# Routing by groups of eight batches, the first rows sent within the attention, the experts' weights split one expert ahead

## The chip, the cores and the metric

The kernel runs on one core of a Trainium2 chip. The metric is device time in microseconds (us) of one launch, smaller is better. The core's engines work side by side and wait for each other by semaphores: PE (TensorE, matmuls), DVE (VectorE), ACT (ScalarE), POOL (GpSimd) and SP (SyncE, which here only issues DMAs). POOL also issues the indirect DMAs, which scatter rows by a list of row numbers.

## The reference

One transformer block with attention and a mixture of experts side by side, over 32 batches of 512 tokens of 256 channels:

```python
x = L0_attn_x                                   # (32, 512, 256)
xn = _layernorm(x, axis=-1)
x = x + attention(xn) + experts(xn)             # 16 heads of 16, causal, ALiBi
# experts: E = 8, hidden 1024, top 2, capacity 80 of each batch
probs = softmax(x @ Wr); topk_probs, topk_experts = top_k(probs, 2)
pos = exclusive running count of the tokens of a batch that chose this expert
keep = pos < 80
h = relu(buf @ W1[e] + b1[e]); y = h @ W2[e] + b2[e]
out = sum over the 2 choices of keep * prob * y[token's slot]
```

## The kernel before

It has three stages, each ended by a barrier of all engines.

**Attention** (`attention_phase`). 32 turns, one for each batch. A turn has 24 points (`POINTS`, k = 0 to 23), three for each of eight pairs of heads. At a point PE makes scores (L943, `units`) and, four pairs ahead, the products whose row maxima DVE takes (L920 and L926, then L613, `maxima`); ACT exponentiates (L778, `probs`), POOL masks (L502). PE may start a point's products only when DVE has taken the maxima of the point before (`m_done`). Other work hangs on fixed points: DVE's `between(i, k)` does statistics of batch i + 2 at k = 5, 6, 9, 10, a first guess of 1/sqrt (`guess`) at 10, and scales x at 14 to 17 (`scale_x`, L582), which needs POOL's `root(i + 2)` (16 small dependent operations, L466 to L473, behind the masks of group 1). Turns 1 to 29 are one hardware loop (`Fori`, its branch is L320); turns 0, 30 and 31 are written out. At point 4 DVE keeps the router's `logits`.

**Routing** (`routing_phase`). DVE routes all 32 batches at once (tiles of 128 x 1024) in some 41 dependent steps; PE counts by a triangular matrix; meanwhile the weights of the 8 experts come through a ring of three tiles of 1 MB, are scaled and rounded to float16 by ACT (L1182, high part), and DVE makes the low part (L1236, w1s and w2s). POOL then sends the rows of batches 0 to 7 into `slots`: for each batch one load `xg`, two copies and 8 indirect DMAs (L1088).

**Experts** (`expert_phase`). 32 steps: four groups of eight batches, eight experts each; step n is expert n % 8 of group n // 8. A step is two halves of four units. In a unit PE makes `up` (12 matmuls L1497 into `ps_h`) and `down` (15 matmuls L1510 into `ps_o`); ACT takes ReLU (L1442), DVE the low part (L1455), and once a step DVE keeps the block's output (`keep_y`, L1465 and L1469, into `yo`), which POOL adds to `out` by five indirect DMAs (L1408) in the next step. After these POOL sends the rows of the next group: 2, 2, 1, 1, 1, 1 batches in the group's first six steps (`SENT_AT`). SP loads for each step the rows of batches to be sent (`senders.load`), then the transposed block `xb` (L1385), then, behind a wait for POOL's adds of an earlier block (`added`), `meta` (L1389). All this stands in one queue in this order.

Of the kernel before, what the change touches and what calls it, by code (L numbers as in the profile page):

```python
# [15 lines left out]
F32 = mybir.dt.float32  # L16
# [25 lines left out]
NOWHERE = 2.0 ** 20  # L42
EPS = 1e-5
# [46 lines left out]
def attention_phase(nc, top, x, waT, wpT, wr, w1, w2, c_krows, c_ident, c_ident32, c_maskT, c_blank, xhl_dram, out,  # L90
                    qk_dram, slots, logits, scales):
# [9 lines left out]
    with ExitStack() as ctx:  # L101
# [49 lines left out]
        w_share = sb("w_share", [P, 2, SHARE], F32)  # L151
        blank = sb("blank", [P, GT, ROW], F16)
# [17 lines left out]
        with nc.Block() as block:  # L170
# [73 lines left out]
            @block.gpsimd  # L244
            def _(pool):
                pool.memset(v_ones[:], 1.0)
                pool.memset(blank[:], 0.0)
                pool.wait_ge(s_amax, 3)
                pool.partition_all_reduce(scales[:, V_A:V_R + 1], scales[:, M_A:M_R + 1], P, RMAX).then_inc(s_all, 1)
# [53 lines left out]
        blank_stored = sem("blank_stored")  # L303

# [12 lines left out]
        def run_turns(eng, turn):  # L317

            turn(0, first=True)
            with eng.Fori(1, NB - 2) as i:  # L320
                turn(i)
            turn(NB - 2, norm=False)
            turn(NB - 1, norm=False, front=False)

# [18 lines left out]
        with nc.Block() as block:  # L343
            @block.sync
            def _(sp):
# [65 lines left out]
                def turn(i, first=False, norm=True, front=True):  # L411
                    if not first:
                        stack_qk(i, 3)
# [37 lines left out]
                load_res(NB - 1)  # L451
                store_acc(NB - 1)
# [5 lines left out]
            def _(pool):  # L458
# [67 lines left out]
                def turn(i, first=False, norm=True, front=True):  # L526
# [4 lines left out]
                    mask(i, 0, 2)  # L531
                    if not first:
                        split_y(i - 1)
                    masks(i, 1)
                    if norm:
                        root(i + 2)
                    masks(i, 2)
                    if norm:
                        split_x(i + 2)
                    masks(i, 3)  # L540

# [7 lines left out]
            def _(dve):  # L549
# [107 lines left out]
                def evacuate(i, k, first, front):  # L657

                    if front:
# [18 lines left out]

                def between(i, k, norm):

# [7 lines left out]
                    if k in (21, 22):  # L688

                        n = (21, 22).index(k)  # L690
                        if n == 0:
                            dve.wait_ge(w_landed, 32 * (i + 1))
                        dve.tensor_reduce(w_amax[:, n:n + 1], w_share[:, n], AX.X, ALU.max, apply_absolute_value=True
                                          ).then_inc(w_seen, 1)
                    if k == 23:
                        dve.wait_ge(w_seen, 2 * (i + 1))
                        dve.tensor_tensor(scales[:, M_1:M_2 + 1], scales[:, M_1:M_2 + 1], w_amax[:], ALU.max)
# [37 lines left out]
            def _(act):  # L735
# [68 lines left out]
                def turn(i, first=False, norm=True, front=True):  # L804
                    for k in range(POINTS):
                        evacuate(i, k, first, norm, front)
# [15 lines left out]
            def _(pe):  # L822
# [183 lines left out]
                def turn(i, first=False, norm=True, front=True):  # L1006
                    for k in range(POINTS):
# [19 lines left out]
                        piece(i, k, first, norm, front)  # L1027

# [29 lines left out]

class Senders:
# [3 lines left out]
    def __init__(self, nc, top, xhl_dram, slots, xg, gates, tokens, row_of):  # L1063
        self.xhl_dram, self.slots, self.xg = xhl_dram, slots, xg
        self.gates, self.tokens, self.row_of = gates, tokens, row_of
# [10 lines left out]
    def complete(self, pool, b):  # L1076
        at = self.xg[:, b % 2]
        if b >= 2:
            pool.wait_ge(self.scattered[b % 2], 2 * NT * 16 * (b // 2))
        pool.tensor_copy(at[:, :, ROW_GATES:ROW_TOKEN].bitcast(F32), self.gates[:, b]).then_inc(self.row_made, 1)  # L1080
# [5 lines left out]
    def scatter(self, pool, b, n):  # L1086
        k, j = n % 2, n // 2
        pool.indirect_dma_start(self.slots.bitcast(U32), bass.IndirectOffsetOnAxis(ap=self.row_of[:, k, b, j:j + 1], axis=0),  # L1088
                                self.xg[:, b % 2, j].bitcast(U32), None, bounds_check=self.slots.shape[0] - 1, oob_is_err=False
                                ).then_inc(self.scattered[b % 2], 16)  # L1090


def routing_phase(nc, top, w1, b1T, w2, b2, c_tri, c_erank, c_slot, c_token, logits, scales, gates, tokens, row_of,
                  w1s, w2s, b1s, b2b, xg, senders):

    NB = logits.shape[1]
    N = NB * NT
    with ExitStack() as ctx:
        def sb(name, shape, dt):
            return ctx.enter_context(nc.sbuf_tensor(name, shape, dt))  # L1100

        def sem(name):
            return top.enter_context(nc.semaphore(name))

        def sc(n):
            return scales[:, n:n + 1]

        RING = 3
        ring = sb("ring", [P, RING, NC * HF], F32)
        tri = sb("tri", [P, 2, P], BF16)  # L1110
        erank = sb("erank", [P, E], F32)
        slot_of = sb("slot_of", [P, NB, E], F32)
        one = sb("one", [P, 4, N], F32)
        pk = sb("pk", [P, 2, N], F32)
        t0 = sb("t0", [P, N, E], F32)
        t1 = sb("t1", [P, N, E], F32)
        oh = sb("oh", [P, 2, N, E], F32)
        taken = sb("taken", [P, NB, NT, E], BF16)
        before = sb("before", [P, NB, NT, E], BF16)
        ps_pos = ctx.enter_context(nc.psum_tensor("ps_pos", [P, N * E], F32))  # L1120

        s_c = sem("r_const")
        s_w = [sem(f"w_ring{n}") for n in range(RING)]
        s_amax = sem("b1_amax")
# [509 lines left out]
```

## Time and profile before

| | |
|---|---|
| median of 3 runs (range) | 2596.81 us (2595.89 to 2601.69) |
| the profiled execution: its time, its span | 2602.87 us, 2600.8 us |
| busy share of the span: PE, DVE, ACT, POOL | 85%, 65%, 60%, 47% |
| instructions | 68403 |
| mean granted clock of PE | 0.95 |

The span is from the first to the last instruction that the profiler saw. The shares are means over three stages that have different limits, so each stage is read by itself. The profiled execution is 6.1 us longer than the median.

### The profile page before, as it was taken

To read this page: it belongs to the slowest core of one execution; us is meant where nothing else is said; L and a number is where in the kernel's file an instruction comes from. 1 tells how busy PE (TensorE), PEld (TensorE's weight loads), DVE (VectorE), ACT (ScalarE), POOL (GpSimd) and SP (SyncE) were. 2 spreads that over 40 slices of the span, in tenths; PEclk is the share of its full clock that TensorE was granted. 3 is DMA by queue.
4 is the path that set the end of the run, shared out by engine and by line. 5 is a ranking of instruction groups with operands and counts; after the bars stand their busy time and mean duration, and the time that the engine had idled before them with its cause. 6 is when DMAs were issued, how large, how long until landed. Compare 5 with 4: busy or idle time off the path is not lost. (4 is left out here: it accounts for less than half of the span.)

```text
span 2600.8 us, 68403 instructions
## 1 busy us (share of the span) xinstructions
PE 2206.8 (85%) x24196; PEld 1428.8 (55%) x24196; DVE 1693.6 (65%) x3075; ACT 1568.4 (60%) x2327; POOL 1231.4 (47%) x1705
## 2 busy tenths in 40 slices
PE   2799999999999999999999810089999899899997
PEld 1355555555555555555555410068777678677885
DVE  3789898999989899999899754224333334233333
ACT  1466766766676666676666711256666566566663
POOL 2244454444444444445444306746556555654323
PEclk9899999999999999999999955599999999899998
DMA  2344444444444444444444324544553554454332
GB/s 84 100 156 133 163 133 159 134 160 131 154 145 139 156 132 160 135 164 131 157 136 150 101 99 158 187 89 91 107 90 81 103 91 82 87 103 70 50 57 32
DMA packets 375085, 311.43 MB, mean 120 GB/s; under 512 B 140715, under 2 KB 354977, under 8 KB 374842
## 3 DMA queue, kind: packets, MB, share of 16 engines
q1 hardware_dynamic: 339652, 266.66, 33.7%
q0 software_dynamic: 35328, 43.33, 9.5%
q8 instruction: 71, 1.16, 0.2%
q14 instruction: 34, 0.28, 0.0%
HBM read 138.33 MB, written 162.79 MB: 116 GB/s over the span
## 5 line engine op out<-in xcount | busy, mean ns | idle before, releaser
L778 ACT ACTIVATE probs<-units,scales 128x1024 f32<-128x1024 f32 (+1 forms) x768 | 736.8, 968 | 242.3 <-PE units L943 205.6
L613 DVE TENSOR_REDUCE maxima<-units 128x2 f32<-128x768 f32 (+3 forms) x1024 | 812.2, 818 | 93.0 <-PE units L926 92.6
L1497 PE MATMUL ps_h<-xb,w1s 128*128 128x320 f16 x3072 | 465.3, 302 | 185.0 <-DMA xb<-slots 184.0
L502 POOL TENSOR_SCALAR_AFFINE_SELECT probs<-probs 128x512 f32<-128x512 f32 x512 | 317.1, 639 | 599.2 <-ACT probs L778 596.6
L1455 DVE TENSOR_TENSOR hs<-relu,hs 128x640 f16<-128x640 f32 x256 | 212.3, 829 | 585.4 <-ACT hs L1442 585.4
L1442 ACT ACTIVATE relu<-ps_h,b1s,scales 128x320 f32<-128x320 f32 x512 | 315.9, 617 | 350.0 <-PE ps_h L1497 349.5
L1497 PEld LDWEIGHTS ps_h<-xb,w1s 128*128 128x128 f16 x3072 | 301.0, 99 | 297.2 <-DMA xb<-slots 188.6
L1510 PE MATMUL ps_o<-w2s,hs 128*128 128x256 f16 x3840 | 462.8, 273 | 0.0
L1510 PEld LDWEIGHTS ps_o<-w2s,hs 128*128 128x128 f16 x3840 | 377.1, 98 | 58.4
L1088 POOL DMA_INDIRECT slots<-xg,row_of x256 | 282.7, 1104 | 218.4 <-DMA xg<-xhl_scratch 136.5
L1408 POOL DMA_INDIRECT out<-yo,meta x160 | 265.1, 1657 | 229.6 <-DVE yo L1469 179.7
L968 PE MATMUL ps_y<-probs,v_ones 128*32 128x512 f32 (+3 forms) x4096 | 331.1, 441 | 6.1 <-DVE y_nrm L636 6.0
L920 PE MATMUL units<-k_st,q_st 51*128 51x384 f16 (+3 forms) x2048 | 286.5, 302 | 49.0 <-ACT probs L778 43.6
L1442 ACT ACTIVATE hs<-ps_h,b1s,scales 128x320 f16<-128x320 f32 x512 | 315.3, 616 | 0.0
L943 PE MATMUL units<-q_st,k_st 53*128 53x512 f16 (+3 forms) x2048 | 275.8, 304 | 4.9 <-DMA q_st<-c_rows 4.1
L926 PEld LDWEIGHTS units<-maskT 64*128 64x128 bf16 x4096 | 183.1, 96 | 79.1 <-issue 1.8
L827 PE MATMUL ps_m<-xT,wa 128*128 128x512 f16 x768 | 193.9, 390 | 20.4 <-DVE xT L589 13.7
L926 PE MATMUL units<-maskT 64*128 64x64 bf16 x4096 | 202.9, 189 | 0.0
L943 PEld LDWEIGHTS units<-q_st,k_st 53*128 53x128 f16 x2048 | 80.9, 93 | 184.3 <-issue 119.9
L968 PEld LDWEIGHTS ps_y<-probs,v_ones 128*32 128x32 f32 x4096 | 112.8, 109 | 118.2 <-issue 84.6
L920 PEld LDWEIGHTS units<-k_st,q_st 51*128 51x128 f16 x2048 | 99.4, 94 | 115.9 <-ACT probs L778 104.7
L751 ACT ACTIVATE qk_rows<-ps_m,scales 128x512 f16<-128x512 f32 x128 | 88.0, 687 | 122.5 <-PE ps_m L827 121.9
(140 smaller groups left out, 2228.5 us busy)
## 6 DMA issues: line engine op xcount, KB each, us to landing
qk_scratch<-qk_rows SPq DMA_DIRECT2D x128, 256.0 KB, 2.2
q_st<-qk_scratch SPq DMA_DIRECT2D x256, 96.0 KB, 2.3
k_st<-qk_scratch SPq DMA_DIRECT2D x256, 96.0 KB, 2.2
slots<-blank SPq DMA_DIRECT2D x32, 680.0 KB, 3.6
xin<-x SPq DMA_DIRECT2D x32, 512.0 KB, 4.2
xhl_scratch<-xhl SPq DMA_DIRECT2D x32, 512.0 KB, 2.7
qk_scratch<-qk_rows SPq DMA_DIRECT2D x128, 128.0 KB, 2.0
w_share<-w SPq DMA_DIRECT2D x64, 256.0 KB, 5.0
```

Of the source, the lines that this page charges most:

```text
L502: pool.affine_select(out=own, in_=own, pattern=[[0, HPG], [1, P]], compare_op=ALU.is_ge, fill=0.0, base=0, channel_multiplier=-1).then_inc ...
L613: last = dve.tensor_reduce(maxima[:, g % 2, :, at_q:at_q + 1].rearrange("p s o -> p (s o)"), units[:, M_SLOT[r], :, at:at + n], AX.X, ALU.max)
L778: act.activation(probs[:, g % 2, 2 * jj:2 * jj + 2, r * T:r * T + size], units[:, S_SLOT[r], :, 0:size], ACT.Exp, scale=sc(S_INV)).then_in ...
L920: pe.matmul(units[:, M_SLOT[r], s, at:at + n], q_st[rows, pr, qt * P:n], k_st[rows, pr, 0:n], start=True, stop=False, skip_group_check=True)
L926: last = pe.matmul(units[:, M_SLOT[r], s, key:key + P // 2], maskT[rows, 0, half], maskT[rows, 1, half, half * (P // 2):(half + 1) * (P // ...
L943: last = pe.matmul(units[:, S_SLOT[r], s, at:at + size], k_st[rows, pr, kt * P:(kt + 1) * P], q_st[rows, pr, kt * P:T], start=True, stop=p ...
L968: last = pe.matmul(ps_y[32 * j:32 * j + 32, kt * P:T], v_ones[:, kt, g * HPG + j, :], probs[:, g % 2, j, P_OFF[kt]:P_OFF[kt] + T - kt * P] ...
L1088: pool.indirect_dma_start(self.slots.bitcast(U32), bass.IndirectOffsetOnAxis(ap=self.row_of[:, k, b, j:j + 1], axis=0), self.xg[:, b % 2, ...
L1408: pool.indirect_dma_start(out_rows, bass.IndirectOffsetOnAxis(ap=meta[:, n % 2, t, at:at + 2].bitcast(I32), axis=0), yo[:, n % 2, t], None ...
L1442: last = act.activation(dst[:, s * HS:(s + 1) * HS], ps_h[:, u % H_BANKS, 0:HS], ACT.Relu, bias=b1s[:, e, m:m + 1], scale=sc(UP_SC))
L1497: last = pe.matmul(ps_h[:, u % H_BANKS, 0:HS], w1s[:, l, c, e, at:at + P], xb[:, n % 2, r, c, s * HS:(s + 1) * HS], start=(i == 0), stop=( ...
L1510: last = pe.matmul(ps_o[:, n % 2, t], hs[:, half, l, k, t * P:(t + 1) * P], w2s[:, r, half * MH + k, e], start=(half == 0 and k == 0 and i ...
```

## The change

- **Routing by groups.** The batches are routed in four groups of eight, on tiles of 128 x 256, as 41 steps of DVE each (class `Routing`). Group 0 is routed in turns 15 to 21 of the attention, group 1 in turns 22 to 28, groups 2 and 3 in the experts' steps 0 to 5 and 8 to 13. The routing stage is gone, with its barrier.
- **Turns 15 to 29 are written out**, the loop runs turns 1 to 14.
- **First rows sent early.** Batches 0 to 7 are sent in turns 22 to 29, one in each, the 8 indirect DMAs in pairs between POOL's masks and its other work.
- **Weights an expert ahead.** The weights come in 32 pieces of 0.5 MB through a ring of three. Expert 0's four pieces are split at the start of the experts' stage, the pieces of expert e + 1 in step e of group 0. Three pieces and the first two blocks of `xb` are loaded before the attention's last store. The weights' scales are made in the last turn.
- **Queues and buffers in the experts' stage.** `meta` has four buffers and is loaded one step ahead, behind `xb`; b2 is loaded by expert (`b2s`); `yo` has one buffer instead of two, and `keep_y` and the scaling are taken in between the low parts; `relu` has three buffers instead of four.

```diff
+EARLY, ROUTED_FROM, SENT_FROM, SENT_EARLY = 15, (15, 22), 22, 8
@@ run_turns
-            with eng.Fori(1, NB - 2) as i:
+            with eng.Fori(1, EARLY) as i:
                 turn(i)
+            for n in range(EARLY, NB - 2):
+                turn(n)
+        ROUTED_AT = ({3: 0, 7: 1, 11: 2, 12: 3, 18: 4, 20: 5, 23: 6}, {3: 7, 7: 8, 11: 9, 12: 10, 18: 11, 20: 12, 23: 13},
...
+        EXPS_AT, COUNT_AT = (0, 9), (3, 12)
@@ SP, attention
+                    if sent(i) is not None:
+                        senders.load(sp, sent(i))
...
                 load_res(NB - 1)
+                for n in range(weights.RING):
+                    weights.load(sp, n)
+                for n in range(2):
+                    blocks.load(sp, n)
                 store_acc(NB - 1)
@@ POOL, attention, turn
                     mask(i, 0, 2)
+                    b = sent(i)
+                    if b is not None:
+                        senders.complete(pool, b)
                     if not first:
                         split_y(i - 1)
                     masks(i, 1)
+                    if b is not None:
+                        senders.scatter(pool, b, 0)
+                        senders.scatter(pool, b, 1)
...
                     if norm:
                         root(i + 2)
+                    if b is not None:
+                        senders.scatter(pool, b, 2)
+                        senders.scatter(pool, b, 3)
                     masks(i, 2)
@@ PE, attention
+                        for h, age in staged(i):
+                            if (age, k) == COUNT_AT:
+                                pe.wait_ge(v_kept, 2 * (i + 1) + 2)
+                                routing.count(pe, h, ps_m[:, 0:GB * NT * E])
+                            if (age, k + 1) == (COUNT_AT[0], Y_TURNED_AT[0]):
+                                pe.wait_ge(routing.made, routing.STEPS * h + routing.COPIED)
@@ the experts' stage
+    METAS, RELUS = 4, 3
@@ SP
-                    if n + 2 < STEPS:
-                        load_slots(n + 2)
+                    at = weights.RING + weights.PIECES * (n + 1)
+                    load_weights(at)
+                    load_block(n + 2)
+                    load_weights(at + 2)
+                    if n + 1 < STEPS:
+                        load_meta(n + 1)
@@ ACT
+                act.activation(b1s[:], b1s[:], ACT.Copy, scale=sc(H_POW)).then_inc(b1_scaled, 1)
+                for n in range(weights.PIECES):
+                    high(n)
@@ DVE
-                def keep_y(n):
+                def keep_y(n, t):
+                    if t == 0:
+                        dve.wait_ge(b2_landed[n % 2], 16 * (n // 2 + 1))
+                        dve.wait_ge(added, GT * 16 * n)
...
                     for k in range(MH):
                         low_h(n, 1, k)
-                    if n + 1 < STEPS:
-                        for k in range(MH):
+                        if n:
+                            for t in range(2 * k, min(2 * k + 2, GT)):
+                                keep_y(n - 1, t)
+                            for t in range(max(2 * k - 2, 0), min(2 * k, GT)):
+                                scale_y(n - 1, t)
+                        if k in (1, 2) and piece_at(n, k - 1):
+                            low(piece_at(n, k - 1))
@@ PE
+                        if n < E:
+                            pe.wait_ge(weights.low_made, weights.PIECES * n + NC)
```

**DVE, points 7 to 12 of a turn.** Before, in the loop (`c_hl` is made of the maxima, `y_nrm` belongs to the batch before, `mv` and `rstd` to the guess):

```order
L607 REGISTER_ALU
L613 TENSOR_REDUCE maxima<-units 128x2
L623 TENSOR_SCALAR c_hl<-maxima 128x2x8
L625 ISA
L626 SCALAR_TENSOR_TENSOR c_hl<-maxima,c_hl 128x2x8
L607 ISA
L613 TENSOR_REDUCE maxima<-units 128x2 x2
L631 REGISTER_ALU
L634 RECIPROCAL y_rec<-ps_y 128x16
L636 SCALAR_TENSOR_TENSOR y_nrm<-ps_y,scales,y_rec 128x4x64
```

and now, in turn 15, at the same place (`one` and `t` are the routing's tiles):

```order
L670 TENSOR_REDUCE maxima<-units 128x2
L680 TENSOR_SCALAR c_hl<-maxima 128x2x8
L683 SCALAR_TENSOR_TENSOR c_hl<-maxima,c_hl 128x2x8
L1240 TENSOR_REDUCE one<-t 128x32
L670 TENSOR_REDUCE maxima<-units 128x2 x2
L1242 RECIPROCAL one<-one 128x32
L691 RECIPROCAL y_rec<-ps_y 128x16
L693 SCALAR_TENSOR_TENSOR y_nrm<-ps_y,scales,y_rec 128x4x64
```

Two steps of the routing now stand ahead of the maxima of point 12 and the normalising of point 13; the register and wait instructions of the loop are gone.

**POOL, a turn that sends a batch** (turn 22). Before, between the split of y and the masks of group 2, came the masks of group 1 and then the root at once. Now:

```order
L531 CAST y_hl<-y_nrm 128x1024
L533 TENSOR_TENSOR y_hl<-y_nrm,y_hl 128x1024
L541 AFFINE_SELECT probs<-probs 128x4x128 x4
L1336 DMA slots<-xg,row_of 20480x272 x2
L505 TENSOR_TENSOR rstd<-rstd 128x4
L507 TENSOR_TENSOR rstd<-rstd 128x4
L510 TENSOR_SCALAR rstd<-rstd 128x4
L512 TENSOR_TENSOR rstd<-rstd 128x4
```

The root, on which DVE's `scale_x` waits, now stands behind two indirect DMAs.

**DVE, a first half of a step that splits weights** (step 1; the low part of a piece is L1568). Before, the five keeps, the five scalings and then the low parts of four units stood in a row:

```order
L1465 SCALAR_TENSOR_TENSOR yo<-ps_o,scales,b2b 128x256 x5
L1469 TENSOR_SCALAR yo<-yo,meta 128x256 x5
L1455 TENSOR_TENSOR hs<-relu,hs 128x640 x8
```

and now:

```order
L1583 SCALAR_TENSOR_TENSOR yo<-ps_o,scales,b2s 128x256 x2
L1574 TENSOR_TENSOR hs<-relu,hs 128x640
L1583 SCALAR_TENSOR_TENSOR yo<-ps_o,scales,b2s 128x256 x2
L1591 TENSOR_SCALAR yo<-yo,meta 128x256 x2
L1568 SCALAR_TENSOR_TENSOR w1s<-ring,scales,w1s 128x1024
L1574 TENSOR_TENSOR hs<-relu,hs 128x640
L1583 SCALAR_TENSOR_TENSOR yo<-ps_o,scales,b2s 128x256
L1591 TENSOR_SCALAR yo<-yo,meta 128x256 x2
L1568 SCALAR_TENSOR_TENSOR w1s<-ring,scales,w1s 128x1024
L1574 TENSOR_TENSOR hs<-relu,hs 128x640
```

The scaled rows, which POOL's adds wait for, come spread over the half instead of at its start, and the second piece of w1 is split behind the third unit.

## Rows read from the trace of the kernel before

**Rows 1.** The page, PE in 40 slices of the span (tenths).

```profile
PE   2799999999999999999999810089999899899997
```

**Rows 2.** Stretches: loop turn, turn 30, between attention and experts, expert step.

```profile
core 0: us, PE busy (x) PEld busy (x) DVE busy (x) ACT busy (x) POOL busy (x), PEclk, DMA share, GB/s
1021.30:1065.76 44.46, 41.89 (x541) 23.30 (x540) 40.28 (x76) 30.66 (x41) 20.51 (x38) 1.00 0.45 146
1421.43:1464.15 42.72, 40.96 (x539) 22.62 (x540) 35.87 (x62) 30.14 (x40) 14.18 (x20) 1.00 0.42 131
1514.65:1698.17 183.52, 1.87 (x4) 0.43 (x5) 80.90 (x74) 33.52 (x18) 94.26 (x84) 0.51 0.47 158
2400.00:2426.14 26.14, 26.14 (x219) 21.13 (x217) 9.84 (x18) 17.17 (x33) 8.84 (x5) 1.00 0.41 61
```

**Rows 3.** DVE in time: the attention's last instruction, the routing's first.

```profile
1513.90 0.75 DVE L653 SCALAR_TENSOR_TENSOR acc<-ps_m,scales,x_res 128x512 f32<-128x512 f32 x1 [1.58 <-PE ps_m L827]
1517.32 1.22 DVE L1208 TENSOR_REDUCE one<-logits 128x128 f32<-128x1024 f32 x1 [2.67 <-PEq L343]
```

**Rows 4.** PE in time: first down, the longest wait but one, last run of downs.

```profile
1710.58 1.80 PE L1510 MATMUL ps_o<-w2s,hs 128*128 128x256 f16 x15
...
2024.45 3.12 PE L1497 MATMUL ps_h<-xb,w1s 128*128 128x320 f16 x12 [9.95 <-DMA xb<-slots]
...
2573.44 8.35 PE L1510 MATMUL ps_o<-w2s,hs 128*128 128x256 f16 x75
```

**Rows 5.** ACT in time: the experts' first ReLU.

```profile
1699.99 0.62 ACT L1442 ACTIVATE relu<-ps_h,b1s,scales 128x320 f32<-128x320 f32 x1 [24.80 <-PE ps_h L1497]
```

**Rows 6.** The weights' ring: instructions (ns minimum/median/maximum).

```profile
L1182 ACT ACTIVATE w1s<-ring,scales x8: 2001/2001/2002, 1529.0 to 1613.8; 128x2048 f16<-128x2048 f32 x8
L1236 DVE SCALAR_TENSOR_TENSOR w1s<-ring,scales,w1s x8: 2344/2351/2352, 1569.3 to 1615.8; 128x2048 f16<-128x2048 f32 x8
```

**Rows 7.** The page, DMA issues: count, KB each, median us to landing.

```profile
xin<-x SPq DMA_DIRECT2D x32, 512.0 KB, 4.2
```

**Rows 8.** DVE in time, points 14 and 15 of a loop turn.

```profile
1049.18 0.41 DVE L582 TENSOR_SCALAR xs<-xin,mv,rstd 128x256 f32<-128x256 f32 x1
1050.17 1.29 DVE L613 TENSOR_REDUCE maxima<-units 128x2 f32<-128x768 f32 x2 [0.58 <-PE units L926]
```

**Rows 9.** POOL in time, the same turn: first and last of the root.

```profile
1044.10 0.20 POOL L466 TENSOR_TENSOR rstd<-rstd 128x4 f32<-128x4 f32 x1
...
1048.60 0.20 POOL L473 TENSOR_TENSOR rstd<-rstd 128x4 f32<-128x4 f32 x1
```

**Rows 10.** PE in time: first q product of loop turn 29, of turn 30.

```profile
1378.11 1.45 PE L827 MATMUL ps_m<-xT,wa 128*128 128x512 f16 x6 [0.39 <-DVE xT L589]
...
1422.21 1.45 PE L827 MATMUL ps_m<-xT,wa 128*128 128x512 f16 x6
```

**Rows 11.** POOL and DVE in time, the routing stage's first sends.

```profile
1577.68 0.98 POOL L1088 DMA_INDIRECT slots<-xg,row_of  x1 [0.30 <-issue]
1578.74 2.35 DVE L1236 SCALAR_TENSOR_TENSOR w1s<-ring,scales,w1s 128x2048 f16<-128x2048 f32 x1 [2.54 <-ACT w1s L1182]
1578.97 2.97 POOL L1088 DMA_INDIRECT slots<-xg,row_of  x1 [0.30 <-issue]
```

**Rows 12.** The chain that ended last, one step of the experts (start, us, what).

```profile
1807.53 1.70 POOL out L1408
...
1815.09 3.72 DMA out<-yo,meta
1819.26 3.95 DMA xg<-xhl_scratch
...
1835.08 1.56 POOL out L1408
```

**Rows 13.** DVE in time, a steady step: low part, five keeps.

```profile
2405.16 0.82 DVE L1455 TENSOR_TENSOR hs<-relu,hs 128x640 f16<-128x640 f32 x1 [2.44 <-ACT hs L1442]
2405.90 2.04 DVE L1465 SCALAR_TENSOR_TENSOR yo<-ps_o,scales,b2b 128x256 f32<-128x256 f32 x5
```

More of the change, by code:

```diff
@@ L151, in attention_phase @@
         w_share = sb("w_share", [P, 2, SHARE], F32)
+        xg = senders.xg
         blank = sb("blank", [P, GT, ROW], F16)
@@ L679, in between @@
                 def between(i, k, norm):
+                    for h, age in staged(i):
+                        if k in ROUTED_AT[age]:
+                            routing.step(dve, h, ROUTED_AT[age][k], None)
                     if norm:
@@ L1326, in expert_phase, with __init__, load @@
-def expert_phase(nc, top, slots, out, scales, w1s, w2s, b1s, b2b, senders):
+                                self.xg[:, b % 2, j].bitcast(U32), None, bounds_check=self.slots.shape[0] - 1,
+                                oob_is_err=False).then_inc(self.scattered[b % 2], 16)
+class Slots:
+    def __init__(self, nc, top, slots, xb, senders):
+        self.slots, self.xb, self.senders = slots, xb, senders
+        self.landed = [top.enter_context(nc.semaphore(f"xb_landed{n}")) for n in range(2)]
+    def load(self, sp, n):
+        if n % E == 0:
+            for scattered in self.senders.scattered:
+                sp.wait_ge(scattered, 2 * NT * 16 * GB // 2 * (n // E + 1))
+        rows = self.slots[n * GS:(n + 1) * GS]
+        for part in range(2):
+            sp.dma_start_transpose(self.xb[:, n % 2, part], rows[:, part * C:(part + 1) * C]
+                                   ).then_inc(self.landed[n % 2], 16)
@@ L1327, in expert_phase @@
+def expert_phase(nc, top, slots, out, b2, scales, w1s, w2s, b1s, routing, senders, blocks, weights):
     NQ = slots.shape[0] // (E * GS)
@@ L1425, in _, with high @@
             def _(act):
+                def high(n):
+                    dst, src, power = high_of(n, 0)
+                    act.wait_ge(weights.landed[n % weights.RING], 16 * (n // weights.RING + 1))
+                    act.activation(dst, src, ACT.Copy, scale=sc(power)).then_inc(weights.high_made, 1)
                 def hidden(n, half):
@@ L1524, in _ @@
                         down(n, 0, k)
+                    if n % E == COUNT_AT and stage_at(n) is not None:
+                        pe.wait_ge(o_kept, GT * n)
+                        routing.count(pe, stage_at(n), counts_in(n))
                     for k in range(MH):
```

594 lines of the change are left out of this document (325 added, 269 removed), and 3 rows, old and new, of the table ROUTED_AT.

## Prediction

> **What bounds the kernel now.** I read the page first for the shape in time [rows 1]: PE is busy nine tenths or more for 22 slices of 65 us, falls to nothing for nearly three, and is full again with small dips. So there are three stages and three questions. The sums of stretches [rows 2] give each its limit. A turn of the attention is 44.46 us, with PE busy 41.89 and DVE 40.28: two engines close to full that wait for each other at every point, so an addition to either can come out as time. Between the stages lie 183.5 us in which PE works 1.87 us: this is routing, sending and the weights, at the end of nothing but latency. A steady step of the experts is 26.14 us with PE busy for all of it, DVE for 9.84, ACT for 17.17, POOL for 8.84. Reading single instructions in time then shows what the steps wait for: the first block's first down starts at 1710.58 and the last run of downs at 2573.44 [rows 4]. Between these stand 31 steps and three units: 31 x 26.14 + 3 x 3.27 (an eighth of a step) = 820.2 us. They took 862.9, so 42.7 us are waits, all on `xb`, one of them 9.95 us.
>
> **Why those waits exist.** In the chain that ended last [rows 12] POOL's first adds of two following blocks start at 1807.53 and 1835.08: 27.6 us for a step with one batch sent, above PE's 26.14, since POOL issues five adds, SP holds its queue until these have landed (3.72), and only then loads `xg` (3.95), on which POOL's sends wait; `xb` stands behind both in SP's queue. In steps with two batches it is worse.
>
> **The change, part by part.** The sum is made on the span, 2600.8 us.
>
> *The hand-over.* Before, from DVE's last instruction of the attention (1513.90 + 0.75 = 1514.65 [rows 3]) to the first down (1710.58): 195.9 us. After: the barrier is still there, 2.7 us [rows 3]. Then ACT and DVE split expert 0's pieces, each half the elements of a row of the ring [rows 6]: 1.0 us high, 1.2 us low. I take 0.4 us for b1 ahead of them, so that the low part of piece 0 is done at 0.4 + 1.0 + 1.2 = 2.6 us. Only then may SP load piece 3 into its tile: 0.5 us of issue (estimate) and 4.2 us, the landing of another 0.5 MB load [rows 7], to 7.3. ACT splits piece 3 before its first ReLU: 8.5 us with a little for semaphores. From the first ReLU (1699.99 [rows 5]) to the first down were 10.6 us, paced by ACT, and this stays. Sum 2.7 + 8.5 + 10.6 = 21.8. The gain is 195.9 - 21.8 = **174.1 us**.
>
> *The waits of the experts.* SP no longer holds `xg` and `xb` behind the adds: `meta` goes last and has four buffers. A step of POOL is then five adds (four take 1807.53 to 1815.09 [rows 12], 1.89 each: 9.4) and per batch 8 DMAs of 0.98 + 0.30 us [rows 11] and some 1.3 for the copies, 11.5. That is 32.4 for two batches and 20.9 for one. Now `yo` has one buffer, so keep_y of block n waits until the adds of block n - 1 have landed. The scaled rows come spread over the half: a unit is 3.27 us, its low part ends 0.8 us behind it (at 4.1, 7.4, 10.6 and 13.9), a keep is 0.4 [rows 13] and a scaling I take at 0.3, so the first two rows are ready at 8 to 9 us of a step, the last at 14.5, and idle POOL ends its adds at 18. In a group's step 0 it sends until 41, 15 into step 1; there adds until 24, sends until 47, 21 into step 2; adds until 30.5, the last landed at 32.3. The keep that waits for it is due at 26.1 + 4.1 = 30.2, and the low part that stands behind the keeps on DVE only at 32.7: nothing reaches PE. From step 3 on POOL catches up by 5 a step. In group 0 the pieces come too: ACT has 26.14 - 17.17 = 9 us idle and gets 4 x 1.0, DVE has 16.3 and gets 4 x 1.2 and seven or so routing steps of 0.4. One place is tight. The low part of the second w1 piece is done at about 13.1 us of a step (third unit's low part at 10.9 behind the first piece's, one keep and two scalings, then 1.2) and the next expert's first up, due at 13.07, waits for it. I take 0.5 us in each of 7 steps, and 2.5 for everything else: 6 us of waits left. The gain is 42.7 - 6 = **36.7 us**.
>
> A rule bears on POOL here. A weight split reads two tensors of SBUF on DVE; when one ran for 2.35 us, the DMA issue beside it took 2.97 instead of 0.98 [rows 11]. The Trainium skill (SBUF - State Buffer, SBUF: two separate sides) says that DVE with two SBUF inputs and GpSimd hold a port pair for the whole instruction and the other blocks. By the rule POOL loses up to 1.2 us to each of four splits a step, 4.8 us; a step with one batch is then 25.7, still under 26.14, and the sum stays while the margin is gone. It speaks against the change all the same, as a rival below takes up.
>
> *The attention's price.* First a gain: at the loop's edge PE waited 0.39 us for DVE's copy of xT and in turn 30, entered without the branch, it did not [rows 10]. 15 edges go, 0.36 us each (first q product minus first q product is 44.10 instead of 44.46): -5.4. Then DVE's steps. A 128 x 256 operation takes 0.41 us [rows 8] and 0.33 net of the overlap with the next; seven a turn are 2.3 us. The bounds: nothing, if all fall into DVE's 4.2 idle us; all of 82 x 0.41 = 34 us, if none does. Turn 30 has 4.4 us less DVE work and is 1.74 shorter [rows 2], of which 0.36 are the edge and some 0.65 transposes left out on PE: 0.7/4.4, a sixth. Adding costs more than removing gives, since points 10 to 14 have no idle DVE time, PE waits for the maxima there, and the steps at 11 and 12 go just there (0.66). With a little for 18 and 20, 1.1 a full turn; 7.1 for turns 15 to 21. The counting makes PE wait for DVE's copy once a group, 1 us together.
>
> *The sends in the turns.* Root now starts behind two DMA issues, 2 x 1.28 = 2.6 us. It ran from 1044.10 to 1048.80 [rows 9] and scale_x began at 1049.18 [rows 8]: just in time. It will end at 1051.4, so DVE stands 2.2 us, of which 0.58 was a wait for PE anyway [rows 8]: 1.6 us a turn. What is queued behind it on DVE are the maxima of point 15, for which PE waits at once. The other six DMAs of a turn have cover: the masks of group 2 are needed by PE four us after they were done, and split_x and the masks of group 3 move by no more than they can. POOL's work becomes 20.5 + 11.5 of 44.5. In turns 22 to 28 the routing steps before point 14 vanish in this wait and only those after cost (0.5): 7 x 2.1 + 1.6 = 16.3. SP's `xg` load stands first in the turn and waits for nothing. Bounds: 0, and 8 x 5.1 = 41 if the DMAs ahead of masks 2 show as well.
>
> Together -5.4 + 7.1 + 1 + 16.3 = **+19 us**.
>
> **Sum.** 2600.8 - 174.1 - 36.7 + 19 = 2409.0 of span. The profiled execution was 2602.87 for this span and 6.1 above the median of 2596.81; the same difference of -191.8 from the median gives **2405 us**. No change means within 0.2% here.
>
> **The rivals.**
> - *The attention pays in full*: 34 for DVE and 41 for POOL, less 5.4, is +70: 2456. For it: the two engines are tight. Against: turn 30's sixth. 0.10, and 0.10 for half of it, 2430.
> - *It pays nothing*, as the steps fill idle time and root gets its slack from PE's: -5.4 alone, 2381. For it: DVE idles 4.2 us a turn. Against: none of that between points 10 and 14. 0.12.
> - *The experts go on waiting*: POOL's port losses and the single `yo` make late adds hold keep_y, low parts and so PE, or the w1 piece is late; waits stay at 42.7, 2442. This is where the skill's rule would decide, with 25.7 of 26.14 us used. 0.15.
> - *Slower*: the ring. Each of the 28 pieces split within steps is loaded only when the piece three before it is finished. If PE waited out each one's whole way, 0.5 + 4.2 + 1.0 + 1.2 = 6.9 us, this would cost 193 us; from 191.8/28 = 6.85 us a piece on, the kernel is slower than before. Against: a piece is ordered 4 units (13 us) ahead. 0.01.
> - *The hand-over stays*, since the first block waits for rows of batch 7 that POOL sends too late. These leave in turn 29, two turns ahead of need, and if it were so the cost is one batch, 11.5 us; at full failure, no change. 0.02, half of it no change.
>
> The forecast has 0.50. The range 2380 to 2445 leaves out the dearest attention and the last two, 0.13 in all. Faster 0.98, same 0.01, slower 0.01.
>
> **What would show it.** Right: first down some 22 us behind the attention's last DVE instruction; turns 15 to 17 of 45.2 us, 23 to 28 of 46.2, with DVE's `xs` (scale_x) waiting 1.5 to 2 us for POOL's `rstd`; PE's waits within the experts under 10 us in all. Wrong: turns 22 to 29 above 48 us; waits of PE for `w1s` in steps 0 to 6, or of DVE `yo` for `out` adds that reach PE; ACT waiting for `ring` within a step.

## The result, and the profile after

The changed kernel takes 2447.08 us (median of 4 runs, 2442.71 to 2448.55) against 2596.35 us of the kernel before beside it (median of 4): a ratio of 0.942, 95% interval 0.940 to 0.944. Timed again in five runs it was 2444.97 us, 0.941 (0.940 to 0.943). It is 6% faster, and it misses the predicted 2405 us by 42 and the upper end of the range by 2. In spans the miss is 32 us (2441.0 against 2409.0). The other 10 come from the spread between executions: the profiled one before lay 6.1 us above its median and that of the changed kernel lies 4.4 below, so that the medians are 149 to 154 us apart and the profiled executions 160. What follows explains the 32 us.

The page of the changed kernel: the span, PE and its granted clock in 40 slices.

```profile
span 2441.0 us, 64946 instructions
PE   2799999999999999998898898599999999999996
PEclk9799999999999999999999999699999999999998
```

The hole of [rows 1] is one slice at 5. But the full slices ahead of it are no longer clean: five of them, all behind 1098 us, stand at 8. The same places by instructions, PE and DVE in time (start, us, instruction, in brackets the idle time before it and what ended it):

```profile
1564.58 0.75 DVE L710 SCALAR_TENSOR_TENSOR acc<-ps_m,scales,x_res 128x512 f32<-128x512 f32 x1 [2.84 <-PE ps_m L937]
```
```profile
1572.05 3.36 PE L1636 MATMUL ps_h<-xb,w1s 128*128 128x320 f16 x12 [7.51 <-DVE w1s L1568]
...
1586.77 0.93 PE L1653 MATMUL ps_o<-w2s,hs 128*128 128x256 f16 x7
...
2413.32 8.35 PE L1653 MATMUL ps_o<-w2s,hs 128*128 128x256 f16 x75
```

- *Hand-over*: the attention ends at 1564.58 + 0.75 = 1565.33, the first down (an x7 here, where the view was cut off) starts at 1586.77: **21.4 us**, predicted 21.8, before 195.9 [rows 3, 4].
- *Experts*: 2413.32 - 1586.77 = 826.5 us, against 820.2 without waits: **6.3 us of waits**, predicted 6, before 42.7.
- *Attention*: its last instruction ends at 1565.33 instead of 1514.65 [rows 3], **50.7 us later where I had 19**. The 32 us that the span misses are all here.

So the attention is taken apart by turns. Stretches of the changed kernel, each from one turn's last DVE step to the next one's: turn 14 (the loop's last), turns 18, 22, 24, 26 and 29, and last everything from turn 30's end to the attention's.

```profile
core 0: us, PE busy (x) PEld busy (x) DVE busy (x) ACT busy (x) POOL busy (x), PEclk, DMA share, GB/s
706.55:750.99 44.44, 41.93 (x543) 23.29 (x540) 40.27 (x76) 30.57 (x41) 20.42 (x38) 1.00 0.45 146
891.00:940.14 49.14, 44.18 (x556) 24.05 (x554) 43.13 (x84) 30.97 (x41) 20.42 (x38) 0.97 0.42 134
1075.50:1124.46 48.96, 43.98 (x553) 24.34 (x552) 44.41 (x84) 31.90 (x42) 27.45 (x47) 0.97 0.55 172
1171.87:1218.81 46.94, 41.23 (x536) 22.84 (x532) 43.19 (x84) 29.88 (x41) 28.43 (x49) 1.00 0.52 164
1267.09:1315.51 48.42, 43.28 (x544) 23.84 (x539) 43.55 (x84) 30.55 (x40) 28.52 (x49) 0.96 0.53 168
1410.78:1457.45 46.67, 41.94 (x542) 23.35 (x540) 41.49 (x77) 30.67 (x41) 28.63 (x49) 1.00 0.52 165
1500.14:1565.33 65.19, 40.03 (x421) 20.63 (x415) 25.66 (x55) 26.12 (x33) 17.57 (x23) 0.80 0.34 95
```

Summed in this way, turns 15 to 21 take 13.3 us more than before (predicted 5.1: 7.1 + 0.5 less seven edges), turns 22 to 29 take 26.3 more (predicted 13.9), turn 30 the same, the last part 65.2 instead of 50.7 (predicted no change); the first turn ends 3.2 earlier. Three things stand out in the rows. DVE is busy 1 to 4 us more. The clock is 0.97 and 0.96 in three turns, where turns 1 to 30 of the kernel before had 1.00. And the last part has PE idle for 25 us.

**DVE's steps beside POOL.** Turn 20, DVE, POOL and PE in time:

```profile
1020.01 1.28 DVE L670 TENSOR_REDUCE maxima<-units 128x2 f32<-128x768 f32 x2
1021.21 1.68 DVE L1290 TENSOR_TENSOR row_of<-one 128x32 int32<-128x32 f32 x1
```
```profile
1020.72 2.13 POOL L524 TENSOR_TENSOR xhl<-xs,xhl 128x1024 f16<-128x1024 f32 x1
```
```profile
1023.72 0.64 PE L1078 MATMUL ps_y<-probs,v_ones 128*32 128x512 f32 x4 [1.43 <-DVE y_nrm L693]
```

The routing step at point 18 works on 128 x 32 elements and takes 1.68 us. It ends at 1022.89, when POOL's subtraction ends (1022.85), and PE waits 1.43 us for what DVE does next. In turns 22 to 29 the victim is a step that was always there, here in turn 24:

```profile
1204.51 2.01 DVE L639 TENSOR_SCALAR xs<-xin,mv,rstd 128x256 f32<-128x256 f32 x1
```
```profile
1203.58 0.97 POOL L1336 DMA_INDIRECT slots<-xg,row_of  x1 [0.30 <-issue]
1204.55 2.45 POOL L541 TENSOR_SCALAR_AFFINE_SELECT probs<-probs 128x512 f32<-128x512 f32 x4
```
```profile
1207.71 0.39 PE L1053 MATMUL units<-q_st,k_st 53*128 53x384 f16 x4 [0.84 <-DVE maxima L670]
...
1209.12 0.39 PE L937 MATMUL ps_m<-wp,yT 128*128 128x256 f16 x2 [0.84 <-DVE acc L710]
```

scale_x took 0.41 us in [rows 8]. POOL's masks now come behind sends and lie beside it: 2.01 us, and PE stands twice. The Trainium skill (SBUF - State Buffer, SBUF: two separate sides) has DVE and GpSimd share one port pair as an "exclusive lock" for the whole instruction, when DVE has two SBUF inputs and the GpSimd instruction reads SBUF, or when DVE is in a mode that uses both of its ports. The row_of step, which has two inputs in SBUF and ends with POOL's, agrees.

Ahead of this, in the same turn, stands the late root. DVE waited 1.63 us for `rstd` before its first xs, and PE then idled in two places where it had not before:

```profile
1203.13 0.28 PE L1053 MATMUL units<-q_st,k_st 53*128 53x256 f16 x2 [0.51 <-DVE maxima L670]
1204.14 1.47 PE L937 MATMUL ps_m<-wp,yT 128*128 128x256 f16 x12 [0.45 <-DVE yT L701]
```

In seven of turns 22 to 29 these two gaps add up to 7.0 us, and the two of 0.84 to 11.8, where the kernel before had one of 0.38. Turn 25, where PE waits 1.70 us for the counting, has of the four only 0.30 for yT.

**The clock.** PE in two stretches of turn 24 and the two that answer to them in turn 26, the second of each pair being project at point 19:

```profile
core 0: us, PE busy (x), PEclk, DMA share, GB/s
1204.50:1209.12 4.62, 2.93 (x40) 1.00 0.43 132
1209.12:1210.53 1.41, 1.41 (x13) 1.00 0.35 117
1299.70:1304.30 4.60, 2.93 (x39) 0.98 0.43 131
1304.30:1306.97 2.67, 2.67 (x12) 0.50 0.38 128
```

The work ahead is the same, with the same gaps. Behind them twelve matmuls take 2.67 us at a granted clock of 0.50 (1.2 GHz) in turn 26; in turn 24 thirteen take 1.41 at 1.00 (2.4 GHz). One such stretch each lies in turns 15, 18, 22, 25, 26 and 28, and two in turn 31, each behind gaps of PE of 0.8 to 3.5 us; a third, longer one begins in turn 31 at 1546.5 and reaches into the hand-over. The kernel before has none in turns 1 to 30 and two in turn 31.

**The last turn.** POOL in time, and PE:

```profile
1519.46 0.63 POOL L541 TENSOR_SCALAR_AFFINE_SELECT probs<-probs 128x512 f32<-128x512 f32 x1 [0.20 <-ACT probs L885]
1526.11 0.38 POOL L582 PARTITION_ALL_REDUCE scales<-scales  x1 [6.02 <-ACT probs L885]
1526.39 2.48 POOL L541 TENSOR_SCALAR_AFFINE_SELECT probs<-probs 128x512 f32<-128x512 f32 x4
...
1545.40 1.04 POOL L531 CAST y_hl<-y_nrm 128x1024 f16<-128x1024 f32 x1 [4.89 <-issue]
1554.00 2.11 POOL L533 TENSOR_TENSOR y_hl<-y_nrm,y_hl 128x1024 f16<-128x1024 f32 x1 [7.56 <-issue]
```
```profile
1556.26 1.01 PE L952 MATMUL ps_m<-ident,y_hl 128*128 128x128 f16 x8 [8.66 <-POOL y_hl L533]
```

The all-reduce is shown as 0.38 us, but 6.02 us stand before it in which POOL does nothing, and 7.56 between the two halves of the last split_y. DVE stood too, since its steps for the powers follow the all-reduce and lie ahead of its copy of yT:

```profile
1526.53 0.60 DVE L745 TENSOR_SCALAR scales<-scales 128x2 f32<-128x2 f32 x1 [5.50 <-POOL scales L582]
```

PE waited 3.50 us for that copy, and 8.66 for the second half of the split.

### The profile page after: what moved, and what is told of

Same layout as the page of the kernel before. It is cut to its first block and busy times, and to the rows that moved or that the text cites. A ratio compares the mean times of both kernels' runs of the same rounds, so it can differ in the third digit from the quotient of the medians.

```text
span 2441.0 us, 64946 instructions
## 1 busy us (share of the span) xinstructions
PE 2213.1 (91%) x24200; PEld 1432.9 (59%) x24200; DVE 1722.5 (71%) x3222; ACT 1568.9 (64%) x2346; POOL 1217.3 (50%) x1705
## 5 line engine op out<-in xcount | busy, mean ns | idle before, releaser
L1336 POOL DMA_INDIRECT slots<-xg,row_of x256 | 274.1, 1071 | 107.9 <-issue 61.3
```

## The experiments

Theory A is the one just read: collisions of DVE with POOL, and the clock that falls behind PE's gaps. Its rival B is the prediction's own picture, in which a step costs its busy time where no cover is. For the last turn, C lays both gaps on the all-reduce, D lays the second on SP's early loads. "Before" is the unchanged kernel, whose single runs beside kernels 1 to 7 and 10 were 2601.7 to 2602.5 us. Kernels 1 to 10 ran once each.

**1. Routing steps off point 18** (changed kernel).

```diff
-({3: 0, 7: 1, 11: 2, 12: 3, 18: 4, 20: 5, 23: 6}, ...
+({3: 0, 7: 1, 11: 2, 12: 3, 20: 4, 21: 5, 23: 6}, ...        # and so in the other full turns
```

> The routing steps that stood behind point 18 of a turn stand behind 20, and those of 20 behind 21; nothing else is changed. Theory A (DVE and POOL get in each other's way at SBUF): a step with two tiles of SBUF at point 18 lies beside POOL's split_x, takes 1.7 us instead of 0.18 and holds up y_nrm, for which PE waits 1.4 to 1.7 us at point 21. Then turns 15, 17, 18 and 20 get shorter by 1.5 us each, 6 us in all, turns 16 and 19 (a step with one tile there) do not move by more than 0.3, and turns 22, 24, 25 and 27 give some 1 us each; span 2431 to 2435. Theory B (DVE has no idle time left, so a step costs its own 0.2 to 0.4 us wherever it stands): no turn moves by more than 0.5 us, span 2440 to 2442.

Span 2434.2. Turns 15, 17, 18 and 20 got 1.7, 1.5, 1.4 and 1.3 us shorter, 16 and 19 moved by 0.0 and 0.2: as A said, turn by turn. The same step of turn 20, now behind point 21:

```profile
1019.41 0.18 DVE L1290 TENSOR_TENSOR row_of<-one 128x32 int32<-128x32 f32 x1
```

0.18 instead of 1.68 us. Turns 22 to 29 together moved by only 0.8 (381.9 to 381.1) where I had expected four, with the low clock in turns 24, 26 and 28. In these turns of the changed kernel the sends push split_x behind point 18, and PE waited no more than 0.4 us for y_nrm: there was nothing to win.

**2. The sends in other gaps of POOL.**

```diff
                         senders.complete(pool, b)
+                        senders.scatter(pool, b, 0)
                     split_y(i - 1)
+                    scatter 1
                     masks(i, 1)
-                    scatter 0, 1
                     root(i + 2)
-                    scatter 2, 3
                     masks(i, 2)
-                    scatter 4, 5
                     split_x(i + 2); masks(i, 3)
-                    scatter 6, 7
+                    scatter 2 to 7
```

> POOL issues a batch's eight DMAs elsewhere in the turn: one ahead of split_y, one behind it, six behind the masks of group 3; none between the masks of group 1 and the end of split_x. Theory A: both the late root (DVE's xs waits 1.6 us) and the masks of group 2, which it moves beside scale_x (a row of 2.01 us instead of 0.41), vanish, and with them +2.5 us at points 17 to 19 and +1.75 at point 20; turns 22 to 29 come to 45.5 us each instead of 47 to 49, span 2420 to 2425. Theory B (POOL's work itself is what the turn cannot take): turns 22 to 29 keep their length within 1 us, as the next turn's masks are late instead; span 2436 to 2441.

Span 2434.1; turns 22 to 29 gave 7.0 us (381.9 to 374.9) of the 18 that A expected (to eight times 45.5). The late points 17 to 20 were gone, but two new waits came. One is again A's: with split_x back in its place the routing steps behind point 18 lay beside it, and in turns 22, 24, 25 and 27 PE waited 1.4 to 1.7 us for y_nrm. The step in turn 24, 0.38 us in the changed kernel:

```profile
1208.69 1.68 DVE L1259 TENSOR_TENSOR before<-before,taken 128x64 bf16<-128x64 bf16 x1
```

The other is PE in turn 24:

```profile
1183.74 0.39 PE L1047 MATMUL units<-q_st,k_st 53*128 53x512 f16 x2 [1.33 <-DMA q_st<-c_rows]
```

Six sends in a row stand at the turn's start, and the small rows of q_st land later at point 6; these waits are 10.9 us in turns 22 to 29, against 0.5 in the changed kernel. I read this as the DMAs' doing, and did not test it apart.

**3 and 4. The powers last; the early loads late.**

```diff
 # 3: powers last
-                    if is_last(i): wait; partition_all_reduce        # ahead of masks(i, 2)
                 run_turns(pool, turn)
                 split_y(NB - 1)
+                wait; partition_all_reduce
 # DVE: power(0) to power(10) behind the last add_input instead of at points 13 to 23
 # 4: loads behind acc
+                store_acc(NB - 1)
                 for n in range(weights.RING): weights.load(sp, n)
                 for n in range(2): blocks.load(sp, n)
-                store_acc(NB - 1)
```

> The all-reduce of the weights' maxima stands behind POOL's last split_y instead of ahead of the last turn's masks of group 2, and DVE's eleven steps for the powers stand at the end of the attention. The last turn now holds 6.0 us of POOL ahead of the all-reduce, for which DVE's power waits 5.5, and 7.6 us of POOL between the two halves of the last split_y. Theory C (the first comes with the all-reduce, the second with what POOL has to fetch again after it): both go, the turn's tail from the last mark to the last acc falls from 65.2 to 52 to 54 us, and the hand-over grows by 2 to 4, since the powers come later; span about 2431. Theory D (the second gap comes from the transfers that SP orders at that time): only the first goes, tail 59 to 61, span 2436 to 2438.

> SP orders the first three pieces of weights and the first two blocks behind the last store of acc instead of ahead of it. Theory D: the 7.6 us between the halves of POOL's last split_y go, the tail from the last mark to the last acc falls from 65.2 to 58 us, while the first down comes some 25 us behind the last acc instead of 21.4, or later; span 2437 or above. Theory C: the 7.6 us stay, the tail stays at 65 and only the hand-over grows; span 2445 to 2455.

With the powers last the final part fell from 65.2 to 52.8 us, both gaps gone; the hand-over became 23.3, span 2431.8. With the loads behind the store the final part stayed at 64.2, the hand-over grew to 30.5, span 2447.4. The two halves of the last split_y in kernel 3, then in kernel 4:

```profile
1543.08 1.04 POOL L531 CAST y_hl<-y_nrm 128x1024 f16<-128x1024 f32 x1 [6.33 <-issue]
1544.20 2.12 POOL L533 TENSOR_TENSOR y_hl<-y_nrm,y_hl 128x1024 f16<-128x1024 f32 x1
1552.52 0.38 POOL L602 PARTITION_ALL_REDUCE scales<-scales  x1 [6.21 <-issue]
```
```profile
1550.81 2.11 POOL L533 TENSOR_TENSOR y_hl<-y_nrm,y_hl 128x1024 f16<-128x1024 f32 x1 [6.88 <-issue]
```

The 6.33 us ahead of the cast are POOL's wait for the last y_nrm; the kernel before has 6.30 there. C holds and D falls: the 7 us before POOL's first TENSOR_TENSOR behind the all-reduce come and go with the all-reduce, not with the loads. Kernel 3 moved DVE's steps for the powers too, so how much of the first 6 us reached PE through them and how much through POOL's late masks is not separated.

**5 to 7. One extra DVE instruction in the kernel before.** The tiles are 128 x 256 elements (32 x 8 in a partition); the expectation gives their size wrongly as 128 x 32, and the 0.2 us that follow from it should read 0.41.

```diff
+                    if k == 18:                                      # 6: k == 20
+                        dve.tensor_tensor(probe[:, 0], probe[:, 1], probe[:, 2], ALU.mult)
+                        # 7, at 18: dve.tensor_reduce(probe[:, 0, :, 0], probe[:, 1], AX.X, ALU.max)
+                        # in each of the three: DVE waits here until it is done
```

> The kernel before, with one DVE product of two SBUF tiles (128 x 32 in float32, into a tile that nobody reads) behind point 18 of each of the 32 turns, and nothing of the change. Theory A: it lies beside POOL's split_x, takes 1.7 us instead of 0.2, and PE waits for y_nrm at point 21: each turn 1.3 to 1.6 us longer, span 42 to 50 us above the kernel before. Theory B: 0.2 to 0.3 us a turn, 6 to 10 us in all.

> The same product behind point 20. Theory A: POOL has finished split_x by then, the product takes 0.2 us and a turn grows by 0 to 0.2 us: 0 to 6 us in all. Theory B: the same 6 to 10 us as behind point 18.

> A tensor_reduce over one tile of the same size (128 x 32 to 128 x 4 values of 8) behind point 18, in place of the product. Theory A: with one input it does not collide, takes 0.2 to 0.4 us and a turn grows by 0.1 to 0.3 us: 3 to 9 us in all. Theory A is wrong if the turns grow by 1.3 us here too; then it is the place and not the two inputs.

Times 2695.2, 2608.3 and 2612.4 us against 2601.7: **+93, +7 and +11**. The product in turn 21 of kernel 5, then POOL beside it and PE behind it:

```profile
1114.86 1.99 DVE L692 TENSOR_TENSOR probe<-probe 128x256 f32<-128x256 f32 x1
```
```profile
1114.44 2.13 POOL L488 TENSOR_TENSOR xhl<-xs,xhl 128x1024 f16<-128x1024 f32 x1
```
```profile
1117.81 0.64 PE L974 MATMUL ps_y<-probs,v_ones 128*32 128x512 f32 x4 [1.87 <-DVE y_nrm L639]
```

At point 20 the median product took 0.416 us and a loop turn stayed at 44.45; the one-tile reduction at 18 took 0.410 and a turn 44.78. So it is neither the busy time nor the place but the pair of inputs at that place. The time of kernel 6 lies within what B expected too, but B had it in each turn, and there it is not: the loop's turns are as before, the last turn is 2.9 us longer, and the rest lies outside the attention. In kernel 7 the turns do pay, 0.33 us each, about the step's busy time as B has it, and its 11 us are above A's 3 to 9. For kernel 5 A had 42 to 50 us and measured was twice that. Turns of 21 and 18 of kernel 5 show why:

```profile
1078.71:1126.56 47.85, 43.42 (x543) 0.96 0.42 140
985.93:1032.32 46.39, 42.00 (x542) 1.00 0.44 140
```

With the clock at 1.00 a turn grows by 1.9 us, the wait. In 19 of turns 2 to 29 the clock also falls behind the wait, and the turn grows by 3.4. The reader may take this as the price list: a wait of 1.9 us, and 1.5 more for the clock.

**8. Ring of two.** `RING, PIECES = 2, 4` in the changed kernel.

> The changed kernel with a ring of two pieces instead of three, so each piece of weights is ordered one piece later. As the prediction has it, a piece is ordered half a step ahead at the least and the way of it is 7 us, so the experts' stage stays within 2 us of 834.9; the hand-over, where pieces 2 and 3 are waited for, grows by 2 to 5 us from 21.4. The rival (PE waits out a part of each piece's way): the stage grows by 28 times 1 to 3 us.

Experts' stage 834.9 us as in the changed kernel, hand-over 23.5, span 2441.2. The ring has margin; the prediction's rival of a slower kernel was far off. By chance turn 18 had no low clock here, with the same instructions and the same waits of PE: 47.56 us instead of 49.14, so that one such stretch costs 1.6.

**9. Root first.** The first two sends of a turn stand behind `root(i + 2)` instead of ahead of it.

> The changed kernel with POOL's first two sends of a turn behind root instead of ahead of it: root ends in time again, while the masks of group 2 are as late as before, since four sends stand between. The prediction's term (DVE's wait for root costs 1.6 us a turn): turns 22 to 29 lose 1.3 to 1.8 us each, 10 to 14 in all. Theory A (what costs is the masks beside scale_x and what the clock then takes): DVE no longer waits for rstd, yet turns 22 to 29 lose less than 6 us in all.

Turns 22 to 29 took 384.9 us, 3.0 *more*, with low clock in all eight. DVE no longer waited for rstd, but the masks now hit another step of turn 24:

```profile
1207.76 1.62 DVE L679 TENSOR_SCALAR c_hl<-maxima 128x16 f16<-128x16 f32 x1
```
```profile
1211.00 0.61 PE L936 MATMUL ps_m<-wp,yT 128*128 128x256 f16 x2 [1.77 <-DVE acc L709]
```

128 x 16 elements, 0.17 us in the changed kernel (L680), take 1.62, and PE stands for 1.77 in one piece. My term for the sends had 10 to 14 us to be won here, and this it refutes: getting rid of DVE's wait made nothing faster. It does not show that the late root costs nothing. PE's two gaps behind it (7.0 us) are gone but for 0.3, and over turns 22 to 29 PE idles 3.2 us less (35.6 instead of 38.8). But the masks, which I had costed at nothing, still hit DVE, and four more low stretches of 1.6 us are 6.4: 6.4 - 3.2 is about the 3.0 us more.

**10 and 11. Everything moved.** The changed kernel with 1 and 3, the table loads ahead of turn 0, PE's wait for the counting behind the scores of point 13, and the sends where POOL idles, three of them singly, then three and two; 11 also has the last turn's weight maxima at points 20 to 23.

```diff
+                    scatter 0; split_y(i - 1); scatter 1; masks(i, 1)
+                    root(i + 2); scatter 2; masks(i, 2)
+                    split_x(i + 2); scatter 3, 4, 5; masks(i, 3); scatter 6, 7
-                    at = (4, 5, 6, 7) if is_last(i) else (21, 22, 23)
+                    at = (21, 22, 23, 20)                            # 11
```

> The changed kernel with every cause that the trace showed moved at once: no routing step behind point 18; the powers and their all-reduce last; the five table loads ahead of turn 0 instead of at turn 15; PE's wait for the counting's copy behind the scores of point 13 instead of ahead of them; a batch's sends one ahead of split_y, one behind it, one behind root, three behind split_x, two behind the masks of group 3. If PE's gaps were what made the granted clock fall to 0.50 (eight such stretches in the changed kernel, 1.7 us each), most of these go too. Theory A and C together: turns 15 to 21 within 1 us of 44.45 on the mean, turns 22 to 29 within 1, the last turn's tail 51 to 53, hand-over 22 to 24; span 2400 to 2412. Theory B: turns 22 to 29 still 46.5 us and more, span 2415 or above.

> As the version with every cause moved, and the last turn's maxima of the weights stand behind its points 20 to 23 again, where DVE has nothing else to do, instead of behind 4 to 7, where PE waited (points 8 and 9 came 2.0 us late, with one stretch of granted clock 0.50). Theory A with the clock: the tail falls from 53.9 to 51 or 52 us and no stretch of clock 0.50 is left in the turns; span 2392 to 2394, time 2388 to 2397, 0.979 to 0.981 of the changed kernel. Theory B: the tail stays at 54, since the steps cost the same wherever they stand.

> The changed kernel itself, timed again on the chip of the next one, so that the two can be compared: 0.942 of the kernel before, 2443 to 2449 us.

Kernel 10 took 2396.8 us, span 2395.0, less than either theory had (A 2400 at the least): turns 15 to 21 1.9 us above before, 22 to 29 3.0 above, final part 53.9, where A had 51 to 53. In kernel 11 the final part is 52.1, span 2395.2, a little above what was expected. Kernel 11, in five runs beside the changed kernel: **2396.89 us, ratio 0.922 (0.920 to 0.924) to before**, against 0.941 (0.940 to 0.943), which makes it 0.980 of the changed kernel (0.977 to 0.982, the two errors added in squares). Turns 18 and 24 of it:

```profile
887.03:932.40 45.37, 42.71 (x562) 23.90 (x560) 41.65 (x84) 31.13 (x41) 20.47 (x38) 1.00 0.46 146
1156.62:1201.31 44.69, 41.18 (x527) 22.69 (x522) 42.06 (x84) 30.04 (x40) 28.55 (x48) 1.00 0.55 169
```

DVE and POOL do all that they did, and turn 18 takes 45.4 instead of 49.1 us, turn 24 44.7 instead of 46.9. None of its turns 1 to 30 has a low stretch of the clock; turn 31 has two at its end, as the kernel before. The attention ends at 1519.5, 4.9 us later than before. The table loads and the counting's wait were never moved alone; that they cost is read from turns 15 (PE waited 1.84 us for the small rows of q_st, with SP's five extra loads ahead in its queue) and 18 (1.70 for DVE's copy), and from kernel 11, where the first wait is gone and the second is 1.04.

**What idle time and clock make together.** For turns 22 to 29: PE's idle time in gaps above 0.15 us, the number of low stretches, and what is left of the length when the idle time and 1.6 us for each low stretch (turn 18 of kernel 8) are taken off.

| kernel | length | PE idle | low stretches | left |
|---|---|---|---|---|
| before | 355.6 | 20.3 | 0 | 335.3 |
| changed | 381.9 | 38.8 | 4 | 336.7 |
| changed, second profile | 382.6 | 43.8 | 1 | 337.2 |
| 1, steps off 18 | 381.1 | 39.9 | 3 | 336.4 |
| 2, sends in gaps | 374.9 | 34.8 | 2 | 336.9 |
| 9, root first | 384.9 | 35.6 | 8 | 336.5 |
| 11 | 358.5 | 21.0 | 0 | 337.5 |

What is left agrees within 1.1 us in all versions of the changed kernel. So of the 26.3 us that these turns grew, 18.5 are idle time of PE, some 6.4 the clock (an estimate, four times 1.6), and 1.4 are left without a cause.

## Why the prediction was wrong, step by step

- **Hand-over, 174.1 us: right.** 21.4 instead of 21.8, and by its parts too: ACT's first ReLU, at 1575.76, comes 10.4 us behind the attention's end (summed 11.2) and the first down 11.0 behind it (summed 10.6).
- **Experts, 36.7 us: right in size, not in content.** 6.3 us. Of the 3.5 for late w1 pieces nothing came. PE's gaps in the steps are three, 3.8 us in all: the counting of groups 2 and 3 waits 1.2 each for DVE's keep, and once 1.4 follow directly behind it; I had only "everything else" for it. The clock fell behind the first, and twelve ups took 3.31 us instead of 1.79. The 42.7 us before were misread too, as "all on `xb`". PE's waits for `xb` there are twelve, 34.6 us in all. Beside them PE worked 11.7 us at a clock of 0.50, some 5.9 us of the other eight (an estimate: half of that time). They went with the waits, so the term came out. The page has 20 slices at nine tenths ahead of the hole and not 22, which no term uses.
- **Loop edges, 5.4: not shown.** PE's wait for xT at point 2 is gone in turns 15, 22 and 29; in nine others, behind a routing step at point 23, it is there again with 0.3 to 0.5 us. Turn 21, written out and with two routing steps only, took 44.15 instead of 44.46. No run moves the edges alone.
- **DVE's steps, 7.1, and counting, 1: the failed step, first part.** Turns 15 to 21 paid 13.3 net instead of 5.1. A step was priced by its busy time times a share exposed. Four of them lay beside POOL's split_x and cost 5.9 in all (experiment 1), the counting some 1.4 a time and not 0.5, and two stretches of low clock 1.6 each. SP's five table loads had no term; in turn 15, where they stand, PE waited 1.84 for q_st.
- **Sends, 16.3: the failed step, second part.** 26.3 net instead of 13.9. The late root was there, as said (DVE waited 1.3 to 2.0 us for rstd in seven turns), and was priced at 12.8 (eight times 1.6) where PE idled 7.0 for it. "The masks of group 2 are needed by PE four us after they were done" was true of PE and left DVE out: beside scale_x they made PE idle 11.8 us, and three of the four low stretches followed on that. The sign that I had named for being wrong, turns above 48 us, came in four of the eight.
- **The last turn, at nothing: the failed step, third part.** It took 14.5 us more, nearly half of the 32. The diff moves the all-reduce into it, and I gave it no price; in the routing stage it had stood behind 18.7 us in which POOL idled anyway.
- **The clock** stood in no term. Six low stretches of some 1.6 us in turns 15 to 30 are 10 us (an estimate). Those of turn 31 are not counted, as the kernel before has two there as well. The number of low stretches differs between executions, and other waits can hide it: on the second profile turns 22 to 29 had one such stretch instead of four and took 382.6 instead of 381.9 us, since PE waited 5.9 us for q_st instead of 0.5.

By its cause the rival that came nearest is "the attention pays": +50.7 us lie between its full price of +70 and the half of it, but its bound counted busy times too, so this is no hit of its picture. In time alone "the experts go on waiting", 2442, is nearest, and nothing of it happened. The rule of the Trainium skill (SBUF - State Buffer, SBUF: two separate sides) was weighed for the experts and not for the attention, where DVE and POOL meet in every turn. In the experts the trace agrees with it, the longest send taking 1.99 us instead of 0.97, but POOL had margin: PE waited for no `xb`.

## What to carry to other kernels

Before moving an instruction of DVE into a full schedule, look at what POOL does in that moment, not only at whether DVE is free: a step of 0.2 us cost 1.7, and one that was shifted on POOL stretched a DVE step that nobody had touched. Price a new gap of the engine at full load by the gap and by the clock that may fall behind it. An instruction whose row is short but always has idle time ahead of it has no known price until it stands on a full queue. And when a fix makes nothing faster, count the idle time that it removed before calling the cause wrong: root first took away 7.0 us of gaps, and a longer gap and the clock took them back.

## What the runs showed of the hardware

- DVE beside POOL: a product of two SBUF tiles took 0.41 us alone and 1.99 beside POOL's subtraction, ending within 0.3 us of it; a reduction of one tile at the same place 0.41. Tensor-scalar steps with one input stretched too, beside POOL's masks (0.41 to 2.01, 0.17 to 1.62).
- In the turns the granted clock fell to 0.50 for a stretch behind PE gaps of 0.8 us (twice) to 2.6 us, but not behind every one, and not in the same turns of two executions. One stretch was worth 1.5 to 1.6 us.
- PARTITION_ALL_REDUCE: 5.8 to 6.3 us of empty POOL ahead of its 0.38, in the changed kernel and each version of it; and, where it stands in the last turn, 6.7 to 7.8 us before the next TENSOR_TENSOR on POOL, while masks and a cast between them ran at their usual time.
